# Another order of the sixteen heads in the attention tiles of a kernel on eight cores

## The diff under test

Both head loops go through the heads from 0 to 15. The score matmuls, which took all four heads of one row group (and bank) before the next, now go round the four row groups. The value products, which took the eight heads of half 0 before the eight of half 1, now take two heads of half 0, two of half 1, and so on. The mask matmuls, the exponentials and all waits stay as they are.

```diff
-                    av_order = ([h for h in range(16) if h % 4 < 2] +
-                                [h for h in range(16) if h % 4 >= 2])
                     for st in range(lo, hi):
-                        for head in av_order:
+                        for head in range(16):
                             av_last[((head // 2) // 4, 64 * (head % 2))] = (st, head)
...
-                        for r in range(4):
-                          for j in range(4):
-                            h = 4 * j + r
+                        for h in range(16):
+                            r, j = h % 4, h // 4
                             lastb[r] = mm(
...
-                        for head in av_order:
+                        for head in range(16):
                             u = head // 2
```

## What the kernel has to compute

```python
q = rms_norm((x @ Wq).reshape(b, t, H, HD).transpose(0, 2, 1, 3), q_g)
kv = x @ Wkv
k = rms_norm((kv @ Wk).reshape(b, t, H, ROPE).transpose(0, 2, 1, 3), k_g)
v_c = (kv @ Wv).reshape(b, t, H, HD - ROPE).transpose(0, 2, 1, 3)
scores = jnp.einsum('bhtr,bhsr->bhts', q[..., :ROPE], k) / math.sqrt(HD)
scores = jnp.where(causal, -jnp.inf, scores)
probs = jax.nn.softmax(scores, axis=-1)
out_c = jnp.einsum('bhts,bhsd->bhtd', probs, v_c)
...
x = x + out @ Wo + ffn(xn, weight, bias)
```

## The kernel as it stood

| what | before |
|---|---|
| time, median of 2 runs | 4995.16 us |
| profiled execution, its own time | 4913.84 us |
| its span, slowest core | 4912.3 us |
| TensorE busy, whole span | 3363.8 us (68%) |
| ScalarE busy, whole span | 627.3 us (13%) |
| attention stage (2380 to 4400 us): TensorE busy | 1796.94 of 2020 us |
| attention stage: ScalarE busy | 610.98 of 2020 us |
| attention stage: granted TensorE clock, mean | 0.87 |

### One profiled run, no edit

One profiled execution on the slowest core, in us unless ns is written; L12 is line 12 of the kernel. 1 busy time (PEld: TensorE's weight loads), 2 busy tenths in 40 slices (PEclk: granted clock), 3 DMA queues, 4 the chain that ended last, 5 costly groups with the idle time before them and its releaser, 6 DMA issues.

```text
span 4912.3 us, 61902 instructions; the slowest of 8 cores (4892.0 to 4912.3 us)
## 1 busy us (share of the span) xinstructions
PE 3363.8 (68%) x26106; PEld 2578.9 (52%) x26106; DVE 1221.3 (25%) x2264; ACT 627.3 (13%) x587; POOL 85.2 (2%) x164
## 2 busy tenths in 40 slices
PE   0455577667711045547899999699997997964777
PEld 0233345555500012212588888288883884654777
DVE  7422211221167767661100000200001001013000
ACT  0000000000000000000133433034430341110000
POOL 0000000000000000000000000000000000001111
PEclk6555577777755567768699999699996997775898
DMA  3111110000000000100000000000000000000222
GB/s 118 60 39 35 35 47 14 14 13 9 9 21 17 17 19 20 34 17 26 1 2 2 2 2 2 0 2 2 2 2 0 2 2 1 18 23 11 64 65 65
DMA packets 50904, 101.99 MB, mean 21 GB/s; under 512 B 8582, under 2 KB 26822, under 8 KB 50632
## 3 DMA queue, kind: packets, MB, share of 16 engines
q1 hardware_dynamic: 45512, 89.50, 5.8%
q0 software_dynamic: 5120, 8.53, 0.8%
HBM read 81.09 MB, written 16.78 MB: 20 GB/s over the span
## 4 chain that ended last, share of the span: by engine, by line
PE 60%; DVE 20%; issue 7%; ACT 7%; DMA 3%; SPq 1%; DVEq 1%; POOL 0%; ACTq 0%; POOLq 0%
PE psA L151 35%; PE psB L151 20%; ACT arena L914 6%; PE psA L156 5%; DMA arena<-xown 2%; DVE arena L503 1%; SPq L144 1%; DVE arena L396 1%; DVEq L108 1%; DVE arena L394 1%; DVE arena L735 1%; DVE arena L595 1%; DMA arena<-arena 1%; DVE arena L399 1%; DVE arena L858 1%
## 5 line engine op out<-in xcount | busy, mean ns | idle before, releaser
L151 PE MATMUL psA<-arena 32*128 32x128 f32 (+5 forms) x15616 | 2027.0, 311 | 346.7 <-DVE arena L986 103.1
L151 PEld LDWEIGHTS psA<-arena 32*128 32x128 f32 (+4 forms) x15616 | 1731.5, 205 | 648.0 <-issue 613.6
L151 PE MATMUL psB<-arena 128*64 128x128 f32 (+3 forms) x9814 | 1083.2, 327 | 241.7 <-ACT arena L914 75.8
L151 PEld LDWEIGHTS psB<-arena 128*64 128x64 f32 (+3 forms) x9814 | 742.7, 155 | 550.9 <-issue 532.8
L156 PE MATMUL psA<-arena 128*128 128x128 f32 (+1 forms) x608 | 262.6, 432 | 912.2 <-DVE arena L384 461.7
L914 ACT ACTIVATE arena<-psA,arena 128x1024 f32<-128x1024 f32 x544 | 604.2, 1115 | 1330.4 <-PE psA L151 1330.4
L156 PEld LDWEIGHTS psA<-arena 128*128 128x128 f32 (+1 forms) x608 | 106.3, 175 | 1069.0 <-issue 1069.0
L946 DVE TENSOR_TENSOR arena<-psB,arena 128x1024 f32<-128x1024 f32 x24 | 29.4, 1225 | 929.3 <-PE psB L151 929.3
L942 DVE COPY arena<-psB 128x1024 f32<-128x1024 f32 x16 | 19.6, 1225 | 656.8 <-PE psB L151 656.8
L625 ACT ACTIVATE arena<-psB,arena 16x128 f32<-16x128 f32 x16 | 5.8, 360 | 1186.1 <-PE psB L151 1186.1
L820 ACT ACTIVATE arena<-psA,arena 16x1024 f32<-16x1024 f32 x4 | 4.4, 1107 | 1056.5 <-PE psA L151 1056.5
(11 more groups left out here) (84 smaller groups left out, 914.7 us busy)
## 6 DMA issues: line engine op xcount, KB each, us to landing
arena<-xb SPq DMA_DIRECT2D x64, 512.0 KB, 3.4
arena<-xown SPq DMA_DIRECT2D x48, 512.0 KB, 4.6
out<-arena SPq DMA_DIRECT2D x32, 256.0 KB, 2.2
arena<-out POOLq DMA_DIRECT2D x128, 64.0 KB, 2.8
out<-arena SPq DMA_DIRECT2D x128, 64.0 KB, 2.1
arena<-wq SPq DMA_DIRECT2D x8, 512.0 KB, 9.4
arena<-fw SPq DMA_DIRECT2D x8, 512.0 KB, 3.4
arena<-wop SPq DMA_DIRECT2D x8, 512.0 KB, 6.4
```

The source lines that it names most:

```text
L151: lambda e: e.matmul(out, lhsT, rhs, start=start, stop=stop, tile_position=tp, skip_group_check=skipg),
```

## Expected

TensorE was taken to set the attention's time. From 4,914 us, 240 unmasked tiles lose 70 to 310 us of overlap at the same clock; with the clock falling, 240 x 1.8 = 430 us in all: 5,340 us, between 5,040 and 5,720.

## Timing with the edit

The edit cost 5.0% of the run time.

The changed kernel takes 5159.07 us (median of 11 runs) against 4919.99 us (median of 10 runs of the kernel before, on the same chips; the two runs known ahead of the prediction, with their median of 4995.16 us, are among the ten). That is 239 us slower. The ratio is 1.0499 with a 95% interval of 1.0463 to 1.0534; it leaves out the executions in which four of the cores ran at a lower clock than the others and took some per cent longer.

The account below looks back on a forecast made before the run.

Parts of the forecast that it names:

- two costs: Unmasked attention tiles: lost overlap of exponentials with TensorE, 70 to 310 us; clock falling in part of the tiles, 430 us.
- The forecast tile: Unmasked attention tile at the same clock: scores X plus 4.70 us, 5.5 to 6.5 us in all, against 5.20 before.
- forecast 0.8 to 1.8: Scores X of one tile, in us, shrinking from 2.82; 0.8 if row groups run wholly parallel.
- the forecast's form: Tile as a chain: scores X, 0.4 us, 2.22 of exponentials, 0.15, 1.93 of value products: X + 4.70 us.
- The 0.4 us: Delay after a tile's scores until ScalarE starts the first exponential, estimated from 1.81 less half of 2.82.
- The clock term: Attention's unmasked tiles: pauses drop the granted clock for part of them, some 1.8 us more per tile in all, 430 us.
- Slow tiles: Attention tiles at the slow clock: value products 3.29 us instead of 2.20, scores slowed too, 8 to 9 us a tile.
- part of the tiles: Share of attention tiles expected to lose the clock, not given as a number.
- the 1.8 us a tile: Extra time over all 240 unmasked tiles, given in all with the clock fall: 240 x 1.8 = 430 us.
- the first cost: Unmasked attention tiles: both exponential overlaps lost, 0.3 to 1.3 us more a tile, 70 to 310 us at the same clock.
- The way to end not slower: Attention: row groups wholly parallel, X 0.8 us, clock held, about 4,990 us; chance 0.08 within 2%, 0.03 faster by over 2%.
- TensorE will now pause some 2.5 us in every tile: Attention tiles: TensorE pauses of this size, given as the reason the clock falls to 0.50 in part of them.

Follow-up runs that it names:

- run 28: Not a follow-up run: "run" is a verb here; most attention tiles after the change run 28 of the 32 value-product records at clock 0.50.

## Afterwards

### Why the prediction was right, and where its sum was not

**The direction and the range held.** Slower by over 2% was forecast with a time of 5,340 us between 5,040 and 5,720; measured were 5159.07 us, a ratio of 1.0499 (1.0463 to 1.0534). The forecast loss of about 430 us was 239. In what follows a tile is 128 queries against 128 keys for all 16 heads; 240 are unmasked, and 225 of these are directly followed by another such tile and could be timed. A float32 matmul shows as two records.

**The main cause is TensorE's clock.** The prediction named two costs: ScalarE's work, the exponentials, comes out from under TensorE's, and the clock falls because TensorE now stands still in every tile. The second is nearly the whole net loss. Most attention tiles after the change run 28 of the 32 records of their value products at a granted clock of 0.50 (1.2 GHz), 3.26 us against 1.75 at 1.00, and take 6.8 us; the few that keep the clock take 5.25 us, against 5.20 of a full-clock tile before. TensorE waits twice in a tile, for the first and for the second half of the exponentials. With seven matmuls put into the two waits, whose result nothing reads, the clock held, the mean tile fell from 6.70 to 5.28 us and the kernel from 5159 to 4822 us, below the 4920 of before. With only two matmuls in the second wait it took 4818.5 us (one execution). In mean tiles, 225 of them: the clock costs (6.70 - 5.25) - (5.54 - 5.20) = 1.11 us more than before, 250 us; the work at full clock costs 5.25 - 5.20 = 0.05 us more, 11 us. The rest of the attention gives back some 12 us, which leaves 249, against 239 us measured. The Trainium skill, "TensorE: Matmul & The Clock Gate", "What's actually happening", tells of two clock levels that follow TensorE's recent activity; by that rule a kernel that waits more can lose clock to it. The traces agree on the levels, with 0.50 and 1.00 in the same tile; that waiting decides it they do not show, as the last paragraph of this part says.

**At full clock the two halves of the change cancel.** The prediction had 0.3 to 1.3 us more per tile at the same clock, a tile of 5.5 to 6.5 us and 70 to 310 us in all, for the exponentials that no longer hide; measured were 5.25 us a tile, below that range, and some 11 us. The scores turned round the row groups, alone, brought the tile from 5.20 to 4.60 us and the kernel to 4628 us (0.9387, 0.9312 to 0.9463). The value products in the new order, on top, take it from 4.60 to 5.25, because fourteen of sixteen heads then wait for both exponentials. The value order alone took 5334 us (1.0817, 1.0730 to 1.0904). So the change is a gain of 292 us and a loss of 531 us (5159 - 4628); of that loss 225 x (5.25 - 4.60) = 146 us are the wait for both exponentials and 225 x (6.70 - 5.25) = 326 us the clock, and nearly all of the rest lies in the masked tiles and the work between them, whose part of the attention is 57 us longer than with the score order alone.

**The terms that were mis-sized.** The forecast tile was the scores, 0.4 us until ScalarE starts, 2.22 us of exponentials, 0.15, and 1.93 us of value products. In a full-clock tile the scores took 1.17 us, inside the forecast 0.8 to 1.8 (its lower end, 8 records of 88 ns, is 0.70 us and not 0.8); ScalarE started 0.14 us after their modelled end (1.31 us from the first score), not 0.4; both exponentials took 2.12; the 28 value records took 1.68 us until the next scores. That is 1.31 + 2.12 + 0.14 + 1.68 = 5.25, where the forecast's form gives 1.17 + 4.70 = 5.87. The 0.4 us had been worked out as 1.81 less half of 2.82, as if the first half of the scores took half of their time; in the trace of before that first half ends 1.72 us after the first score starts, and ScalarE follows 0.09 us later. The value products were scaled from 2.20 us, a modelled length that contains the tail of the last matmul; the same 32 records took 2.02 us until the next scores in the kernel with the new score order alone.

**The clock term was about right by two errors that offset.** Slow tiles were put at 8 to 9 us, with the scores slowed as well, in part of the tiles. They take 6.8: the clock is back at 0.94 in the stretch of the scores, and only the value products pay. On the other side many more tiles are slow than "part of the tiles": 205 of 225. The forecast also took dense tiles to be granted 1.00 and the tile of before as 5.20 us; 54 of its 225 tiles took 6.6 us already, so the clock had something to give back there. Of the 1.8 us a tile that were forecast in all, the middle of the first cost, 0.3 to 1.3 us, leaves about 1.0 us for the clock, against 1.11 measured. That this came out near is luck; what made the forecast of the time too long is the first cost, put at some 190 us (240 x 0.8) where the tiles show 11.

**The way to end not slower was real, and larger than said.** It was put at about 4,990 us, with the clock held and the scores at 0.8 us. With the clock held by added matmuls the kernel took 4801 to 4822 us, with the scores at 1.17: a mean tile of 5.25 to 5.32 us, under the 5.54 of before with its slow tiles.

**What brings the clock down is not settled.** "TensorE will now pause some 2.5 us in every tile" was given as the reason; the two waits are 1.39 + 0.57 = 1.96 us. But the kernel with the new score order alone waits 1.39 us in a tile and was granted 1.00 in the stretches read, and with seven matmuls added behind the value products, both waits still empty, 194 of 225 tiles kept the clock. Filling either wait, with 2 or 5 matmuls, was enough. The value order alone waits less than the score order alone, 0.25 and 0.67 us in a tile, and lost the clock in 193 of 225 tiles; the kernel before waits 0.25 us and lost it in 54. So matmuls added to the changed kernel held the clock, in most tiles at least, wherever they were put, in a wait or not, and no sum of waits found here separates the kernels that keep the clock from those that lose it. Whether the waits themselves take part is not shown.

### What to carry to other kernels

Matmuls that use 32 rows of the array should go round the four row groups; here that alone was worth 6% of the kernel. The order of the consumers decides as much: let them take first what is ready first, or the gain is given back, and here nearly twice over, since the clock fell too. Read the granted clock inside one period of the loop, not over the stage: 0.77 over the stage was 1.00 and 0.50 in turns, and the group that grew was one whose instructions had changed in nothing but their order.

### What the hardware showed that was not expected

Sixteen float32 score matmuls of 32 rows took 2.82 us (weight loads 2.63 us busy) one row group after the other, and 1.17 us (0.98 us) when neighbours lay in different groups, 2.4 times faster. The weight loads of one tile, in the kernel before and in the one with the new score order alone:

```profile
3004.52 2.63 PEld L151 LDWEIGHTS psA<-arena 32*128 32x128 f32 x32 [0.17 <-issue]
```

```profile
2600.31 0.98 PEld L151 LDWEIGHTS psA<-arena 32*128 32x128 f32 x32 [0.17 <-issue]
```

Within a row group the loads start some 110 ns apart, and those of four different groups 7 ns apart. The Trainium skill, "TensorE: Matmul & The Clock Gate", "The mechanism", says that a weight load overlaps with running matmuls only when the row group differs; the trace agrees in so far as the loads of different groups start nearly together and the 32 of a tile take 0.98 us in place of 2.63.

Adding matmuls whose result nothing reads made the changed kernel faster: two matmuls a tile, 0.5 us in a wait, brought the time from 5159 to 4818.5 us. And a kernel can lose the clock while it looks full: in the kernel before, TensorE was busy 19.13 of 20 us in a stretch with a granted clock of 0.87:

```profile
3020.00:3040.00 20.00, 19.13 (x225) 17.32 (x222) 1.23 (x1) 6.67 (x6) 0.00 (x0) 0.87 0.01 2
```
